# Local attention in units of four heads, with later divisions and transposes and one rotary sum on GpSimd

**Profiler page.** The page is one execution under the profiler, slowest core; times in us unless marked ns, Lnnn a source line. Parts: engine busy times, 40 slices in busy tenths (PEclk is TensorE's granted clock), DMA queues, the critical chain, the costliest instruction groups (busy, mean ns, idle before and its releaser), DMA issues. The chain is left out here.

```text
span 2261.6 us, 38836 instructions
## 1 busy us (share of the span) xinstructions
PE 1885.6 (83%) x12576; PEld 1039.8 (46%) x12576; DVE 1723.3 (76%) x4299; ACT 1325.9 (59%) x2865; POOL 855.5 (38%) x710
## 2 busy tenths in 40 slices
PE   5888888866889989779627589999999999999975
PEld 2333333322444444334315246666656566666543
DVE  6999999984677777412266689899976899999875
ACT  5777777731444444234352368888873688888731
POOL 5787888841022222224421443333321333333211
PEclk8999999995999999789858789999999999999997
DMA  5333333203111111032260400000001000000011
GB/s 152 118 101 113 115 117 114 83 28 99 24 44 37 37 44 39 22 108 88 64 210 26 142 14 6 6 1 1 1 5 25 1 6 6 1 1 2 4 35 29
DMA packets 102297, 117.06 MB, mean 52 GB/s; under 512 B 27780, under 2 KB 78255, under 8 KB 101104
## 3 DMA queue, kind: packets, MB, share of 16 engines
q1 hardware_dynamic: 98000, 106.51, 15.9%
q0 software_dynamic: 4096, 8.06, 1.1%
HBM read 71.44 MB, written 38.11 MB: 48 GB/s over the span
## 5 line engine op out<-in xcount | busy, mean ns | idle before, releaser
L392 POOL TENSOR_TENSOR m_bu<-m_dtu,m_brow 128x1024 f32<-128x1024 f32 x128 | 299.7, 2356 | 56.6 <-DVE m_hs L816 54.7
L816 DVE TENSOR_TENSOR_SCAN m_hs<-m_ps_da,m_bu 128x1024 f32<-128x1024 f32 x128 | 292.4, 2284 | 3.6 <-POOL m_bu L392 2.5
L1361 ACT ACTIVATE a_pt<-a_ps_s 128x1024 f32<-128x1024 f32 x128 | 131.1, 1024 | 227.0 <-PE a_ps_s L1139 227.0
L2857 ACT ACTIVATE l_pe<-l_ps_s,l_nbias,l_qs 128x192 f32<-128x192 f32 (+1 forms) x512 | 244.4, 487 | 32.2 <-DVE l_nbias L3013 32.1
L521 PE MATMUL m_ps_y_ps<-m_prod,m_ident 128*128 128x512 f32 x512 | 243.8, 599 | 0.0
L1478 DVE TENSOR_REDUCE a_mpad<-a_ps_s 128x4 f32<-128x1024 f32 x128 | 156.9, 1226 | 92.3 <-PE a_ps_s L1131 91.1
L1131 PE MATMUL a_ps_s<-a_heads 32*128 32x256 f32 x1024 | 187.9, 447 | 43.1 <-DVE a_mpad L1478 28.5
L668 ACT ACTIVATE m_ps_da<-m_dt,m_a_neg 128x510 f32<-128x510 f32 x256 | 165.9, 681 | 75.9 <-DVE m_hs L816 75.2
L1139 PE MATMUL a_ps_s<-a_qm,a_heads 32*128 32x256 f32 x1024 | 185.6, 439 | 1.6 <-ACT a_pt L1361 1.2
L2629 PE MATMUL l_ps_s<-l_kT,l_qT 128*128 128x384 f32 (+1 forms) x512 | 179.9, 433 | 0.0
L2867 ACT COPY l_pT<-l_ps_t 128x256 f32<-128x256 f32 (+1 forms) x256 | 122.7, 479 | 72.8 <-PE l_ps_t L2639 46.0
(11 more groups left out here) (337 smaller groups left out, 4517.6 us busy)
## 6 DMA issues: line engine op xcount, KB each, us to landing
m_brow<-state_rows SPq DMA_DIRECT2D x64, 512.0 KB, 4.4
slots<-m_void SPq DMA_DIRECT2D x16, 516.0 KB, 5.4
e_xs<-slots SPq DMA_DIRECT2D x16, 258.0 KB, 2.7
ys<-m_void SPq DMA_DIRECT2D x8, 512.0 KB, 5.6
qk<-a_qk SPq DMA_DIRECT2D x16, 256.0 KB, 2.0
a_heads<-qk SPq DMA_DIRECT2D x64, 64.0 KB
ew_w<-in_w SPq DMA_DIRECT2D x2, 2048.0 KB, 12.4
e_yy<-ys SPq DMA_DIRECT2D x16, 256.0 KB, 5.3
```

What stands on the lines that cost most here:

```text
L392: nc.gpsimd.tensor_tensor(bu[s % 4][:, :, :], dtu[p][:, :, :], b2, ALU.mult).then_inc(bu_rd, 1)
L816: dve.tensor_tensor_scan(hs[s % 4][:, :, :].rearrange("p h t -> p (h t)"), da[s % 2][:, :, :, :].rearrange("p h q t -> p (h q t)"), bu[s % ...
L2857: nc.scalar.activation(pe_[u % 2][:, h, 0:nk], s_ps[u % 2][:, h * 192:h * 192 + nk], ACT.Exp, bias=nbias[:, u % 2, h:h + 1], scale=qs[b % ...
```

**Timings so far.**

| what | value |
|---|---|
| median of 3 runs | 2266.01 us (2258.45 to 2269.83) |
| the profiled execution's own time | 2263.39 us |
| its span | 2261.6 us |
| PE (TensorE matmul) busy | 1885.6 us, 83% |
| DVE (VectorE) busy | 1723.3 us, 76% |
| ACT (ScalarE) busy | 1325.9 us, 59% |
| POOL (GpSimd) busy | 855.5 us, 38% |

**Computes.**

```python
DIM, DEPTH, HEADS, DIM_HEAD, WINDOW = 128, 2, 8, 64, 64      # 4096 tokens, as 16 blocks of 256
def _layer(x, ...):
    h = shift_token(x)
    q, k, v = split(h @ wqkv)                # 3 x 512 columns, eight heads of 64
    q, k = l2norm(q) * qs, l2norm(k) * ksc
    q, k = rotary_xpos(q, k)                 # q * cos * scale + rotate_half(q) * sin * scale
    # queries in windows of 64; each sees the keys of its own window and of the window before
    sim = einsum('bhwid,bhwjd->bhwij', bq * 8, bk)           # j runs over 128 keys
    mask = (i < j) | (i > j + WINDOW) | (j == -1)
    attn = softmax(where(mask, -big, sim))
    x = x + einsum('bhwij,bhwjd->bhwid', attn, bv) @ wo
    ...                                      # layer norm, gated feed-forward
```

**Patch.** The score units become four to a block, of four heads and 128 keys each. Chunk 1 is computed as two windows of 64 queries with 128 keys apiece. For its first window the product with the values needs the last 64 rows of chunk 0 and the first 64 of chunk 1 together; two DMAs for each block put them into a new tile, `near`. The division and the transposes both come two steps behind the scores, the exponentials one. The division is one tensor_tensor with a broadcast for four heads. The queries' rotary sum goes from VectorE to GpSimd. `hT` gets two buffers, `v` three in place of four. The order on TensorE, ScalarE and VectorE is written anew.

```diff
-    U, Q, K = NCH * NP, 0, 1
+    HU, Q, K = 4, 0, 1
+    NU = NH // HU
+    U = NCH * NU
...
-        hT = m.sb("hT", [P, T + 1])
+        hT = [m.sb(f"hT{i}", [P, T + 1]) for i in range(2)]
...
+                def bring_near(n, b):
+                    l, z, k = at[n], b % 3, NB * n + b
+                    sp.wait_ge(l.v_sb, NCH * (b + 1))
+                    at_least(sp, l.pv_mm, U * (b - 1))
...
+                    sp.dma_start(near[k % 2][0:HD, :], v[z][HD:P, 0, :]).then_inc(near_in, 16)
+                    sp.dma_start(near[k % 2][HD:P, :], v[z][0:HD, 1, :]).then_inc(near_in, 16)
...
+                def rotary_sum(l, b, c):              # GpSimd
+                    i = NCH * b + c
+                    pool.wait_ge(l.rot_rd[Q], i + 1)
+                    nc.gpsimd.tensor_tensor(c1[Q][:, :, :], c1[Q][:, :, :], c2[Q][:, :, :], ALU.add).then_inc(l.sum_rd[Q], 1)
...
                 def scores(n, b, u):
-                    both = s_ps[u % 2][:, 0:384].rearrange("p (h k) -> p h k", h=2)[:, :, 0:nk]
-                    pe.matmul(both, identb[:, :], mask[:, :, 192 - nk:], start=True, stop=False)
-                    pe.matmul(both, qT[p][:, j, c * P:(c + 1) * P], kT[p][:, :, j, k0:k0 + nk],
-                              start=False, stop=True).then_inc(l.s_mm, 1)
+                    pe.matmul(bank, identb[:, :], mask[:, c, :, :], start=True, stop=False, skip_group_check=True)
+                    for k in range(2):
+                        j = 2 * d + k
+                        if c == 0:
+                            last = pe.matmul(bank[:, 2 * k:2 * k + 2, :], qT[p][:, j, 0:P], kT[p][:, :, j, 0:P], ...)
+                        else:
+                            for r in range(2):
+                                q0 = P + r * HD
+                                last = pe.matmul(bank[r * HD:(r + 1) * HD, 2 * k:2 * k + 2, :], qT[p][:, j, q0:q0 + HD],
+                                                 kT[p][:, :, j, q0 - HD:q0 + HD], ...)
...
                 def transpose_p(n, b, u):
-                    for h in range(2): ...            # 128 x 128 each
-                    if c == 1:
-                        for h in range(2): ...        # and two more
+                    for h in range(HU):
+                        last = pe.transpose(t_ps[u % 2][:, h * P:(h + 1) * P], pn[u % 2][:, h, :], ident[:, :])
...
                 def weigh(n, b, u):                   # chunk 1: 64 columns each, one product for a head and window
+                            for r in range(2):
+                                vals = near[(NB * n + b) % 2][:, :] if r == 0 else v[z][:, 1, :]
...
                 def divide(n, b, u):
-                    for h in range(2):
-                        ins = dve.tensor_scalar(pn[u % 2][:, h, 256 - nk:256], pe_[u % 2][:, h, 0:nk], ri[:, h:h + 1], None, ALU.mult)
+                    dve.tensor_tensor(pn[u % 2][:, :, :], pe_[u % 2][:, :, :], ri[:, :].unsqueeze(2).to_broadcast([P, HU, P]),
+                                      ALU.mult).then_inc(l.pn_rd, 1)
...
                 def attend(n, b, first=False, last=0):    # VectorE, the new order of one block
+                        divide(n, b - 1, U - 2)
+                        square_sums(n, b, 1, K)
+                    maxima(n, b, 0)
+                        rotary(n, b + 1, 0, Q)
+                    scale_k(n, b, 1)
+                        divide(n, b - 1, U - 1)
+                    maxima(n, b, 1)
+                        square_sums(n, b + 1, 0, Q)
+                        rotary(n, b + 1, 0, K)
+                        rotary_sum(n, b + 1, 0, K)
+                        residual(n, b - 1, 0)
+                    divide(n, b, 0)
+                        square_sums(n, b + 1, 0, K)
+                    maxima(n, b, 2)
+                        rotary(n, b + 1, 1, Q)
+                        scale_k(n, b + 1, 0)
+                    divide(n, b, 1)
+                    maxima(n, b, 3)
+                        square_sums(n, b + 1, 1, Q)
+                        rotary(n, b + 1, 1, K)
+                        rotary_sum(n, b + 1, 1, K)
+                        residual(n, b - 1, 1)
```

More of the change, by code:

```diff
@@ L188, in layout_local @@
 def layout_local(a):
-    i, j = np.arange(P)[:, None], np.arange(192)[None, :]
-    band = np.where((j >= i) & (j <= i + 64), 0.0, -1e30).astype(np.float32)
+    i, j = np.arange(P)[:, None], np.arange(P)[None, :]
+    first = np.where((j >= i - 64) & (j <= i), 0.0, -1e30)
+    later = np.where((j >= i % 64) & (j <= i % 64 + 64), 0.0, -1e30)
+    band = np.stack([np.stack([x] * 4, 1) for x in (first, later)], 1).astype(np.float32)
     out = {
         "identb": np.eye(P, dtype=np.float32).astype(mybir.dt.np(BF16)),
-        "band": np.ascontiguousarray(np.stack([band, band], 1)).astype(mybir.dt.np(BF16)),
+        "band": np.ascontiguousarray(band).astype(mybir.dt.np(BF16)),
         "rotary": rotary_tables(),
@@ L2441, in phase_local @@
         kT = [m.sb(f"kT{i}", [P, 2, NP, T]) for i in range(2)]
[L2442 to L2447, removed]
+        v = [m.sb(f"v{i}", [P, NCH, INNER]) for i in range(3)]
+        near = [m.sb(f"near{i}", [P, INNER]) for i in range(2)]
+        top, nbias = m.sb("top", [P, HU]), m.sb("nbias", [P, 2, HU])
+        pe_ = [m.sb(f"pe{i}", [P, HU, P]) for i in range(2)]
+        rs, ri = m.sb("rs", [P, 2, HU]), m.sb("ri", [P, HU])
+        pn = [m.sb(f"pn{i}", [P, HU, P]) for i in range(2)]
+        pT = [m.sb(f"pT{i}", [P, HU, P]) for i in range(2)]
         oT = [m.sb(f"oT{i}", [P, NP, P]) for i in range(2)]
@@ L2480, in phase_local @@
         CLEARED = 5
+        near_in = m.sem("near_in")
         NW = 16 * len(t.sources)
@@ L2502, in gather @@
                     sp.dma_start(h[p][0:1, 1::2, HC:], x[P - 1:P, 0::2, HC:]).then_inc(moved[p], 16)
+                def bring_near(n, b):
+                    l, z, k = at[n], b % 3, NB * n + b
+                    sp.wait_ge(l.v_sb, NCH * (b + 1))
+                    at_least(sp, l.pv_mm, U * (b - 1))
+                    if n == 1 and b < 2:
+                        sp.wait_ge(at[0].pv_mm, U * (NB - 1 + b))
+                    at_least(sp, near_in, 32 * k)
+                    sp.dma_start(near[k % 2][0:HD, :], v[z][HD:P, 0, :]).then_inc(near_in, 16)
+                    sp.dma_start(near[k % 2][HD:P, :], v[z][0:HD, 1, :]).then_inc(near_in, 16)
                 def store(g):
@@ L2506, in store @@
                     sp.dma_start(ov[g], ro[g % 2][:, :, :]).then_inc(out_s[g % 2], 16)
[L2508 to L2511, removed]
+                for n in range(2):
+                    for b in range(NB):
+                        bring_near(n, b)
+                        if b in (3, 5):
+                            gather(n, b // 2 - 1)
+                    for g in range(2, NG if n == 0 else 3):
+                        gather(n, g)
                 for g in range(NG):
@@ L2522, in _ @@
                     last = nc.gpsimd.memset(h[i][0:1, 0::2, HC:], 0.0)
-                last.then_inc(cleared_h, 1)
-                nc.gpsimd.memset(hT[:, 0:1], 0.0).then_inc(cleared, 1)
+                last.then_inc(cleared, 1)
+                for i in range(2):
+                    nc.gpsimd.memset(hT[i][:, 0:1], 0.0).then_inc(cleared, 1)
                 for i in range(2):
                     nc.gpsimd.memset(kT[i][:, :, :, :], 0.0).then_inc(cleared, 1)
-                    nc.gpsimd.memset(pn[i][:, :, 0:HD], 0.0).then_inc(cleared, 1)
+                def rotary_sum(l, b, c):
+                    i = NCH * b + c
+                    pool.wait_ge(l.rot_rd[Q], i + 1)
+                    nc.gpsimd.tensor_tensor(c1[Q][:, :, :], c1[Q][:, :, :], c2[Q][:, :, :], ALU.add).then_inc(l.sum_rd[Q], 1)
                 def query_norms(l, b, c):
@@ L2637, in transpose_p @@
                     at_least(pe, l.pT_sb, i - 1)
-                    for h in range(2):
-                        last = pe.transpose(t_ps[u % 2][:, h * P:(h + 1) * P], pn[u % 2][:, h, P:2 * P], ident[:, :])
-                    if c == 1:
-                        for h in range(2):
-                            last = pe.transpose(t_ps[u % 2][:, (2 + h) * P:(3 + h) * P], pn[u % 2][:, h, 0:P], ident[:, :])
+                    for h in range(HU):
+                        last = pe.transpose(t_ps[u % 2][:, h * P:(h + 1) * P], pn[u % 2][:, h, :], ident[:, :])
                     last.then_inc(l.pT_mm, 1)
                 def weigh(n, b, u):
-                    l, z, c, j = at[n], b % 4, u // NP, u % NP
+                    l, z, c, d = at[n], b % 3, u // NU, u % NU
                     pe.wait_ge(l.pT_sb, U * b + u + 1)
-                    if j == 0:
+                    if d == 0:
                         at_least(pe, l.oT_sb, NCH * b + c)
@@ L2653, in weigh @@
                                 pe.wait_ge(ff[0].ob_rd, NG)
[L2654 to L2659, removed]
+                        else:
+                            k = NB * n + b
+                            pe.wait_ge(near_in, 32 * (k + 1))
```

(193 more changed lines are left out.)

63 lines of the change are left out of this document (32 added, 31 removed).

**After the run.** Change in run time: -3.7%.

| what | before | after |
|---|---|---|
| median, us | 2263.76 (4 runs) | 2178.32 (4 runs, 2176.2 to 2184.02) |
| ratio | | 0.9626, 95% interval 0.9602 to 0.965 |
| profiled execution, us | 2263.39 | 2176.2 |
| its span, us | 2261.6 | 2174.4 |
| PE busy over the span, us | 1885.6 | 1781.2 |

The account below looks back on a forecast made before the run. TensorE was to remain the fullest engine at nearly 20 us a block, with a block of about 20.2 us: 3.3 us less, times 32, is 106 us, so 2160 us, range 2115 to 2210 us.

Parts of the forecast that it names:

- softest term: In an attention block TensorE loses 8 of 24 transposes and half the columns of 16 products: 3 us of its 22.8.
- 3.3 us less, times 32, is 106 us: An attention block of about 23.5 us comes to about 20.2 us; over 32 blocks that gives 2160 us.
- VectorE would fall to 16.5 us in a block: VectorE's 21.3 us in an attention block lose two rotary sums, division time and half the small operations, leaving about 16.5.
- The division was taken at 0.69 us: On VectorE one operation of about 0.69 us for four heads replaces four of 0.28 to 0.32: some 1.5 us a block.
- The addition itself was put at 1.2 us: GpSimd gains two additions in a block, about 1.2 us each, by half of 2356 ns.
- ScalarE at 17.5 us: ScalarE's 19.2 us in a block lose 1.5 us of transpose copies, exponentials staying near what they were: 17.5 us.
- The prediction's way to the other side: Two score banks, larger units and GpSimd's sum make each attention step 6.1 us, not 5.05: 2295 us; chance of slower 0.06.

**Why the prediction was right in time and where its steps missed.**

**The main cause is that TensorE's work in a block got shorter.** A block of 256 tokens took 23.55 us and takes 20.31 (the prediction said 20.2), and there are 32. TensorE was busy for 22.9 us of it (97.24% of 23.55) and is busy for 19.3 (94.88% of 20.31), a gain of 3.6 us; the prediction, which named TensorE as the fullest engine, put 3 us on it and called that its softest term. That number had no sum behind it, so its closeness is partly luck; the mechanism, that TensorE's work sets the block, is borne out. Eight transposes added to a block of the new kernel lengthened it by 0.82 us and the kernel by 26 us. Eight added to a block of the old one lengthened it by 0.43 us and the kernel by 16 us. Leaving out most of one VectorE operation twice a block in the old kernel, 1 us of VectorE's time, changed the kernel's time by a ratio of 1.0004 (0.9994 to 1.0013).

TensorE's waits were few before (2.7 us of 100) and stayed few. In 1400 to 1500 us of the new kernel (who waits <- for whom: us in total, times, longest):

```profile
PE l_ps_qk L2641 <- DVE l_c L3060: 2.9, 5, 0.6
PE l_ps_qk L2620 <- ACT l_kT L2903: 1.0, 5, 0.2
```

ScalarE, the third full engine, was given neither more nor less work in any run, so that it bears no part isn't shown by experiment. In the same 100 us of the new kernel all its waits that the profile lists, 12.5 us, are for TensorE, the longest two of them:

```profile
ACT l_v L2886 <- PE l_ps_a L2625: 6.8, 10, 0.8
ACT l_kT L2903 <- PE l_ps_qk L2641: 3.6, 5, 0.7
```

A PE timeline shows where the 3.24 us lie, if each group of matmuls is counted from its start to the start of the next, waits included. Here are the transposes and products of a unit for chunk 1 of the old kernel (four transposes), and then of one for chunk 0 (two):

```profile
1510.21 0.38 PE L2639 MATMUL l_ps_t<-t_ident,l_pn 128*128 128x128 f32 x2
1510.43 0.38 PE L2642 MATMUL l_ps_t<-t_ident,l_pn 128*128 128x128 f32 x2
1510.74 0.45 PE L2657 MATMUL l_ps_o<-l_pT,l_v 128*64 128x128 f32 x4
1511.01 0.40 PE L2659 MATMUL l_ps_o<-l_pT,l_v 128*64 128x128 f32 x4
1511.33 0.28 PE L2628 MATMUL l_ps_s<-t_mask,t_identb 128*128 128x256 bf16 x1
...
1516.28 0.38 PE L2639 MATMUL l_ps_t<-t_ident,l_pn 128*128 128x128 f32 x2
1516.59 0.44 PE L2657 MATMUL l_ps_o<-l_pT,l_v 128*64 128x128 f32 x4
```

and of the new one, where the same row serves four heads:

```profile
1461.01 0.60 PE L2674 MATMUL l_ps_t<-t_ident,l_pn 128*128 128x128 f32 x4
1461.44 0.60 PE L2633 MATMUL l_ps_qk<-t_ident,l_c 128*128 128x128 f32 x4
```

Four transposes cost 0.53 us there and two 0.31 (1516.28 to 1516.59); here four cost 0.43 to 0.49. Summed over one block:

| TensorE, start to start, us | before | after |
|---|---|---|
| masks and scores | 5.41 | 5.35 |
| transposes of the probabilities | 3.78 | 1.86 |
| products with the values | 3.86 | 3.21 |
| all the rest (projections, turns, outputs, their waits) | 10.50 | 9.89 |
| block | 23.55 | 20.31 |

The largest part is the transposes, 1.92 us. By the runs that added eight, the eight that are gone are worth 0.8 us (in the new kernel) or 0.4 (in the old). In the old block 0.29 us of the transposes' time is a wait for a ScalarE copy; the rest goes with the starts of groups, of which there are half as many. How it divides wasn't tried.

**"3.3 us less, times 32, is 106 us": this step failed.** It took every block for a steady one. Thirty blocks' worth of intervals gave 95.7 us, while the first interval of each layer takes 6.1 and 6.2 us more than before, and the two spans differ by 87.2 us. Most of that loss comes from the queries' sum in GpSimd's queue: in the first block GpSimd takes the keys' norms first. In the timeline of the kernel after:

```profile
1317.42 1.67 POOL L2573 TENSOR_TENSOR l_rink<-l_sc,l_mhalf 128x8 f32<-128x8 f32 x1
...
1319.04 1.27 POOL L2552 TENSOR_TENSOR l_c<-l_c 128x512 f32<-128x512 f32 x1
...
1320.37 1.11 PE L2633 MATMUL l_ps_qk<-t_ident,l_c 128*128 128x128 f32 x4 [5.90 <-POOL l_c L2552]
...
1323.71 0.69 DVE L3070 TENSOR_REDUCE l_top<-l_ps_s 128x4 f32<-128x512 f32 x1 [5.95 <-PE l_ps_s L2658]
```

The sum could start at 1316.4, when the rotary products were done. GpSimd first waits for the keys' square sums and then makes the keys' norms, with a power of 1.67 us, so the sum starts 2.6 us later. TensorE stands still for 5.90 us. From 1320 to 1328 us it then has a granted clock of 0.76, so a part of the time at 1.2 and not at 2.4 GHz. In the kernel with the sum on VectorE its wait is 3.08 us, and the clock from 1316 to 1324 us is 1.00, 2.4 GHz. But the kernel before had the same 3.08 us and 0.78 from 1320 to 1326 us, so how much of the loss is the clock isn't separated. With the sum alone put back on VectorE, the kernel took 2168.4 us, about 9.5 us less than the change. The first interval of layer 1 got back all of its 6.1 us (it took 12.82 us), that of layer 2 4.8 of its 6.2; what the other 1.4 us are stays open.

**VectorE would fall to 16.5 us in a block: it fell to 18.8** (92.4% of 20.31). The division was taken at 0.69 us four times. Two of the four overlap GpSimd's addition and take 1.55 us:

```profile
1453.37 0.69 DVE L3084 TENSOR_TENSOR l_pn<-l_pe,l_ri 128x512 f32<-128x512 f32 x1
...
1458.13 1.55 DVE L3084 TENSOR_TENSOR l_pn<-l_pe,l_ri 128x512 f32<-128x512 f32 x1
```

The addition runs from 1457.49 for 1.65 us, to 1459.14, and the division ends 0.54 us later: it is held until the addition is through. So it goes for all 58 divisions that start inside an addition (1.55 or 1.56 us); the other 70 take 0.69 or 0.70. That is 1.7 us in a block, most of the miss. The Trainium skill, SBUF — State Buffer, "Who interferes with whom", says that a VectorE instruction with two SBUF inputs contends with a GpSimd instruction that reads SBUF, and that the second of the two to issue blocks fully until the first is through; for this addition the trace agrees (1.55 us against 0.69). The error cost nothing that can be seen: with the sums back on VectorE and all divisions at 0.69 us VectorE was busy for 18.2 us in a block, and the block was 20.31 us again. With the division split into four operations VectorE was busy for 0.6 us more, and the block was 20.49. The addition itself was put at 1.2 us; alone it takes 1.27 and meeting VectorE's scaling of the keys 1.65.

**ScalarE at 17.5 us** was 17.6 (86.8% of 20.31).

**The prediction's way to the other side**, four steps waiting for a chain through three engines, a block of 24.4 us, didn't come in the new order. The old kernel with only the queries' sum moved to GpSimd had a block of 24.36 us and took 2295.7 us, a ratio of 1.0146. That the numbers agree is chance, as the mechanism was another: the addition holds up VectorE's small products ahead of the exponentials (0.77 us in place of 0.16), and TensorE waits 4.8 us of 100 for divisions where it waited 1.5. So the units, with their new order, bring all the gain, and the sum on GpSimd costs about 9.5 us of it. How much of the gain is the size of the units and how much the later division and transposes wasn't separated.

**What to carry to other kernels.**

When three engines are 80 to 97% busy, a small dose on each (a few operations more, or fewer) tells which one sets the period; their busy shares alone don't. Give the dose both to the kernel before and to the one after: here the same eight transposes cost 0.43 and 0.82 us. A saving per step is multiplied by the steady steps only; for the first one, follow each new queue entry through its queue. Work moved to GpSimd isn't off VectorE if VectorE is held up meanwhile: here VectorE was busy 92.5% with the sum on GpSimd, and 89.6% with the sum on itself.

**What the runs showed of the hardware that I had not expected.**

- VectorE's tensor_scalar is held by GpSimd's addition just as tensor_tensor is: 1.67 us for four of 128x128, 0.87 without it (the first of the four takes 1.09 us in place of 0.28). The Trainium skill, SBUF — State Buffer, "Who interferes with whom", says that tensor_scalar can contend with GpSimd when it runs in a two-port mode; the trace agrees that it contends.
- Even a product of 128x2 is held, 0.77 us against 0.16, so a tiny operation ahead of the exponentials pays too. A reciprocal, with one input, isn't: all 58 that start inside an addition take 0.17 us.
- GpSimd's power of 128x8 (1.67 us, two inputs in SBUF) held nobody: at 1452.36 us the keys' sum ran inside it in 0.69 us, as it did 61 times in the kernel after.
- One more transpose of 128x128 among others lengthened the new kernel's block by 0.10 us, while a row gives 272 to 287 ns for one.
